# Half-sweeps of a graph network unrolled, with three buffers each for high and low parts instead of four and two

**Profiler page.** How to read it: one execution, slowest core, us unless ns; L and a number is a source line. 1 busy time by engine, 2 the same in 40 slices (tenths; PEclk the granted TensorE clock), 3 DMA queues, 4 the chain that set the end, 5 groups by cost and what they waited for, 6 DMA issues and landing times.

```text
span 1733.1 us, 19442 instructions
## 1 busy us (share of the span) xinstructions
PE 1624.4 (94%) x6714; PEld 1204.0 (69%) x6714; DVE 1368.5 (79%) x1168; ACT 1125.3 (65%) x1301; POOL 150.2 (9%) x200
## 2 busy tenths in 40 slices
PE   2299999999999999999999999999899999989998
PEld 2178677677878777778777787877676777744454
DVE  7788888888888888888888889887699999861132
ACT  6677977776777778877777677766565555532222
POOL 0000000000000000000000000000000100017775
PEclk9599999999999999999999999999899999999999
DMA  5199796898989798999888897979101221249887
GB/s 187 54 352 385 276 371 257 314 340 333 352 300 376 285 382 311 366 329 379 326 326 332 313 370 262 383 275 336 71 1 31 73 73 55 79 141 372 314 305 232
DMA packets 76301, 460.02 MB, mean 265 GB/s; under 512 B 9344, under 2 KB 19008, under 8 KB 22080
## 3 DMA queue, kind: packets, MB, share of 16 engines
q1 hardware_dynamic: 72128, 450.62, 70.5%
q0 software_dynamic: 4096, 8.40, 1.5%
HBM read 454.75 MB, written 4.19 MB: 265 GB/s over the span
## 4 chain that ended last, share of the span: by engine, by line
PE 65%; DVE 13%; ACT 6%; POOL 6%; DMA 5%; issue 4%; SPq 0%; POOLq 0%; ACTq 0%; DVEq 0%
PE ps L1322 49%; POOL operand L1195 6%; DVE lo L881 4%; PE ps L1260 3%; PE ps L1248 3%; PE ps L1250 3%; PE ps L1209 2%; PE ps L1249 2%; DMA raw<-adj_t 2%; PE ps L1251 2%; DVE sm L1102 2%; DVE sm L1100 2%; ACT hi L650 2%; DMA operand<-rows,sm 1%; ACT operand L568 1%
## 5 line engine op out<-in xcount | busy, mean ns | idle before, releaser
L881 DVE TENSOR_TENSOR lo<-raw,hi 128x2048 fp32r<-128x2048 f32 x349 | 798.4, 2290 | 149.6 <-PE ps L1322 108.6
L1322 PE MATMUL ps<-hi,split_x 128*128 128x512 f32 x2928 | 728.9, 391 | 0.0
L1322 PEld LDWEIGHTS ps<-hi,split_x 128*128 128x128 f32 x2928 | 552.0, 189 | 119.9
L650 ACT CAST hi<-raw 128x2048 fp32r<-128x2048 f32 x230 | 437.7, 1913 | 161.5 <-DMA raw<-adj_t 142.5
L1322 PE MATMUL ps<-lo,split_x 128*128 128x512 f32 x1464 | 412.8, 404 | 68.2 <-DVE split_x L1130 45.4
L1322 PEld LDWEIGHTS ps<-lo,split_x 128*128 128x128 f32 x1464 | 259.3, 189 | 163.8 <-issue 56.8
L647 ACT ACTIVATE hi<-raw 128x2048 fp32r<-128x2048 f32 x123 | 235.7, 1917 | 66.8 <-DMA raw<-adj 35.4
L1260 PE MATMUL ps<-raw,operand 128*128 128x512 f32 x472 | 210.2, 600 | 4.6 <-DMA raw<-adj_t 4.6
L1260 PEld LDWEIGHTS ps<-raw,operand 128*128 128x128 f32 x472 | 90.1, 193 | 111.3 <-issue 107.0
L1195 POOL DMA_INDIRECT operand<-rows,sm x128 | 124.2, 971 | 42.1 <-issue 37.2
L1174 POOL TENSOR_TENSOR pairs<-near_w 128x8 f32<-128x8 f32 x8 | 1.6, 202 | 1441.5 <-ACT near_w L723 1441.5
(11 more groups left out here) (212 smaller groups left out, 1270.5 us busy)
## 6 DMA issues: line engine op xcount, KB each, us to landing
raw<-adj_t SPq DMA_DIRECT2D x354, 1024.0 KB, 5.1
raw<-adj SPq DMA_DIRECT2D x64, 1024.0 KB, 5.0
kept<-adj_t SPq DMA_DIRECT2D x5, 1024.0 KB, 7.5
rows<-operand SPq DMA_DIRECT2D x8, 256.0 KB, 5.8
operand<-rows,sm POOLq DMA_INDIRECT x128, 4.9
out<-res SPq DMA_DIRECT2D x8, 256.0 KB, 4.5
weight_ident<-eye SPq DMA_DIRECT2D x1, 64.0 KB, 7.3
weight_ball<-w_ball_t SPq DMA_DIRECT2D x1, 64.0 KB, 4.1
```

Source lines behind the costliest of these rows:

```text
L650: nc.scalar.copy(hi[:, n % HI, :], tile).then_inc(hi_ready, 1)
L881: nc.vector.tensor_tensor(lo[:, n % LO, :], loaded(s, t), hi[:, n_hi % HI, :].bitcast(F32), ALU.subtract).then_inc(lo_ready, 1)
L1322: ins = nc.tensor.matmul(ps[:, 4 * half + b, :], w, tile[:, b * BANK:(b + 1) * BANK], start=(t == 0 and j == 0), stop=True, skip_group_che ...
```

**Starting point.**

| | before |
|---|---|
| median of three runs | 1739.96 us |
| the profiled execution | 1734.91 us, span 1733.1 us |
| granted clock of TensorE, mean | 0.98 of full |
| PE matmul busy | 1624.4 us (94%), 6714 matmuls |
| VectorE (DVE) busy | 1368.5 us (79%) |
| ScalarE (ACT) busy | 1125.3 us (65%) |
| DMA moved | 460.02 MB, mean 265 GB/s |
| chain that ended last | PE 65%, DVE 13%, ACT 6%, POOL 6%, DMA 5%, issue 4% |

**Reference program.**

```python
def reference(x, adj, ...):
    h = jnp.maximum(_layernorm(x, axis=-1), 0.0)
    x = x + _L0_gnn_ref(h, adj, ...)   # hyperbolic layer: adj @ xt once, with norms, tanh, artanh
    h = jnp.maximum(_layernorm(x, axis=-1), 0.0)
    x = x + _L1_gnn_ref(h, adj, ...)   # swish(adj @ x @ W + b), twice
    h = jnp.maximum(_layernorm(x, axis=-1), 0.0)
    x = x + _L2_gnn_ref(h, adj, ...)   # row-normalised A @ X @ W_in + (A.T) @ X @ W_out
    h = jnp.maximum(_layernorm(x, axis=-1), 0.0)
    x = x + _L3_gnn_ref(h, adj, ...)   # see below
    return x

def _L3_gnn_ref(x, A, W1, b1, W2, b2, sigma, k):
    def _lap_mul(A, x):
        d = 1.0 / jnp.sqrt(jnp.sum(A, axis=-1))
        return d[:, None] * (A @ (d[:, None] * x))
    z = jax.nn.leaky_relu(_lap_mul(A, x) @ W1 + b1, negative_slope=0.1)
    sq = jnp.sum(z * z, axis=-1)
    d2 = jnp.maximum(sq[:, None] + sq[None, :] - 2.0 * (z @ z.T), 0.0)
    S = jnp.exp(-jnp.sqrt(d2 + 1e-10) / (2.0 * sigma))
    S = jnp.where(ranks < k, S, 0.0)      # the 4 nearest of each row stay
    return _lap_mul(S + A, x) @ W2 + b2
```

**Modification.** The second 16 tiles of each half-sweep are written out too, so that no hardware loop is left, and all waits take their numbers from the tables of tiles. The two rings of buffers become one tensor `parts` of six buffers: three for `hi` (before: four) and three for `lo` (before: two). `zT` and `sq_row` take the first four and the last two of the six. ScalarE makes three high parts ahead of the first half-sweep instead of four. The epilogues keep their places.

```diff
-BODY = 8
-PEELED = 16
-LOOPS = (NK - PEELED) // BODY
-AHEAD_HI, AHEAD_LO = 4, 2
-RAW, HI, LO = 4, 4, 2
+AHEAD_HI, AHEAD_LO = 3, 2
+RAW, HI, LO = 4, 3, 3
...
-        hi = sb("hi", [P, HI, HALF], F32R)
-        lo = sb("lo", [P, LO, HALF], F32R)
+        parts = sb("parts", [P, HI + LO, HALF], F32R)
+        hi, lo = parts[:, 0:HI, :], parts[:, HI:HI + LO, :]
...
-        zT = hi[:, :, :].rearrange("p (a b) n -> p a (b n)", a=2)
-        sq_row = lo[:, :, :].rearrange("p a n -> p (a n)")
+        zT = parts[:, 0:4, :].rearrange("p (a b) n -> p a (b n)", a=2)
+        sq_row = parts[:, 4:6, :].rearrange("p a n -> p (a n)")
...
-        def slot_free(eng, s, t, i, no, tiles, depth):
+        def slot_free(eng, no, tiles, depth):
             if no >= depth:
-                before = tiles[no - depth] if t < PEELED else NK * s + t - depth
-                eng.wait_ge(tile_done, before + 1 + BODY * i)
+                eng.wait_ge(tile_done, tiles[no - depth] + 1)
...
-                sp.wait_ge(tile_done, lo_end[h] + 1)
+                sp.wait_ge(tile_done, lo_end[1 + h] + 1)
...
                 hi_part(0, 2)
-                hi_part(0, 3)
...
                 epi = Woven(epilogue(s + 1))
-                for t in range(PEELED):
+                for t in range(NK):
                     products(t)
                     epi.after(t)
                 epi.finish()
-                with pe.Fori(0, LOOPS) as i:
-                    for t in range(PEELED, PEELED + BODY):
-                        products(t, i)
```

More of the change, by code:

```diff
@@ L60 @@
 for _s in range(LAST):
-    assert all(t < PEELED - RAW - 1 for t in WHOLE[_s])
+    assert all(t < NK for t in WHOLE[_s])
 KINDS = ["enter", "none"] + [s[3] for s in SWEEPS]
@@ L309, in sink @@
         def sink(i):
-            return hi[:, i, :]
+            return parts[:, i, :]
         def flat2(buf):
@@ L387, in wait_operand, with wait_tile @@
             wait(eng, who, e, name)
-        def wait_tile(eng, s, t, i=0):
+        def wait_tile(eng, s, t):
             if (s, t) in last_no:
@@ L396, in wait_tile @@
                 r = ring_no[s, t]
-                eng.wait_ge(raw_in[r % RAW], 16 * (r // RAW + 1) + 16 * (BODY // RAW) * i)
+                eng.wait_ge(raw_in[r % RAW], 16 * (r // RAW + 1))
         def loaded(s, t):
@@ L482, in _, with load @@
                 src = {"T": adj_t, "A": adj}[mat]
-                def load(t, i=0):
+                def load(t):
                     r = ring_no[s, t]
                     if r >= RAW:
-                        before = tile_at[r - RAW] if t < PEELED else NK * s + t - RAW
+                        before = tile_at[r - RAW]
                         s_, t_ = before // NK, before % NK
                         if t_ in WHOLE[s_]:
-                            sp.wait_ge(tile_done, before + 1 + BODY * i)
+                            sp.wait_ge(tile_done, before + 1)
                         else:
-                            sp.wait_ge(lo_ready, lo_no[s_, t_] + 1 + BODY * i)
+                            sp.wait_ge(lo_ready, lo_no[s_, t_] + 1)
                     sp.dma_start(raw[:, r % RAW, :],
-                                 src[bass.ds((t + BODY * i) * P, P), half * HALF:(half + 1) * HALF]
+                                 src[t * P:(t + 1) * P, half * HALF:(half + 1) * HALF]
                                  ).then_inc(raw_in[r % RAW], 16)
-                for t in range(PEELED):
+                for t in range(NK):
                     if (s, t) in ring_no:
@@ L504, in _ @@
                                      ).then_inc(kept_in[half, t], 16)
-                with sp.Fori(0, LOOPS) as i:
-                    for t in range(PEELED, PEELED + BODY):
-                        load(t, i)
             loads = list(last_no)
@@ L637, in epilogue, with hi_part @@
                     yield from normalise(e, half_of(dst, half), "out", when)
-            def hi_part(s, t, i=0):
+            def hi_part(s, t):
                 mat, half, _, _ = SWEEPS[s]
                 n, tile = hi_no[s, t], loaded(s, t)
-                wait_tile(act, s, t, i)
-                slot_free(act, s, t, i, n, hi_tile, HI)
+                wait_tile(act, s, t)
+                slot_free(act, n, hi_tile, HI)
                 if s in SUMMED:
@@ L647, in hi_part @@
                     nc.scalar.activation(hi[:, n % HI, :], tile, ACT.Identity,
-                                         accum_out=sums[:, half, bass.ds(t + BODY * i, 1)]).then_inc(hi_ready, 1)
+                                         accum_out=sums[:, half, t:t + 1]).then_inc(hi_ready, 1)
                 else:
@@ L770, in _, with split_group @@
                     continue
-                def split_group(g, i=0):
-                    if GROUP * g < PEELED:
-                        wait_operand(act, s, g)
+                def split_group(g):
+                    wait_operand(act, s, g)
                     n = sx_no[s, g]
                     if n >= 2:
-                        before = sx_end[n - 2] if GROUP * g < PEELED else NK * s + GROUP * (g - 1)
-                        act.wait_ge(tile_done, before + BODY * i)
-                    nc.scalar.copy(split_x[:, n % 2, :, 0, :], operand[src][:, bass.ds(GROUP * g + BODY * i, GROUP), :]
+                        act.wait_ge(tile_done, sx_end[n - 2])
+                    nc.scalar.copy(split_x[:, n % 2, :, 0, :], operand[src][:, group_rows(g), :]
                                    ).then_inc(sx_hi, 1)
                 epi = Woven(epilogue(s + 1))
-                for t in range(PEELED):
+                for t in range(NK):
                     if (s, t // GROUP) in sx_no and t % GROUP == 0:
@@ L790, in _ @@
                 epi.finish()
[L791 to L796, removed]
             act.wait_ge(neg_done, 1)
@@ L874, in artanh, with lo_part @@
                 did(e, pre + "artanh", nc.vector.scalar_tensor_tensor(dst, w(19), 0.5, w(23), ALU.mult, ALU.add))
-            def lo_part(s, t, i=0):
+            def lo_part(s, t):
                 n, n_hi = lo_no[s, t], hi_no[s, t]
-                dve.wait_ge(hi_ready, n_hi + 1 + BODY * i)
-                slot_free(dve, s, t, i, n, lo_tile, LO)
+                dve.wait_ge(hi_ready, n_hi + 1)
+                slot_free(dve, n, lo_tile, LO)
                 nc.vector.tensor_tensor(lo[:, n % LO, :], loaded(s, t), hi[:, n_hi % HI, :].bitcast(F32), ALU.subtract
@@ L1125, in _, with split_group @@
                     continue
-                def split_group(g, i=0):
+                def split_group(g):
                     n = sx_no[s, g]
-                    dve.wait_ge(sx_hi, n + 1 + (BODY // GROUP) * i)
-                    nc.vector.tensor_tensor(split_x[:, n % 2, :, 1, :], operand[src][:, bass.ds(GROUP * g + BODY * i, GROUP), :],
+                    dve.wait_ge(sx_hi, n + 1)
+                    nc.vector.tensor_tensor(split_x[:, n % 2, :, 1, :], operand[src][:, group_rows(g), :],
                                             split_x[:, n % 2, :, 0, :].bitcast(F32), ALU.subtract).then_inc(sx_lo, 1)
                 epi = Woven(epilogue(s + 1))
-                for t in range(PEELED):
+                for t in range(NK):
                     if (s, t // GROUP) in sx_no and t % GROUP == 0:
@@ L1140, in _ @@
                 epi.finish()
[L1141 to L1145, removed]
             wait(dve, "a", LAST + 1, "z_sq")
@@ L1303, in _, with products @@
                     wait(pe, who, s, name)
-                def products(t, i=0):
+                def products(t):
                     if t in WHOLE[s]:
@@ L1313, in products @@
                         n = sx_no[s, t // GROUP]
-                        pe.wait_ge(sx_lo, n + 1 + (BODY // GROUP) * i)
-                        pe.wait_ge(hi_ready, hi_no[s, t] + 1 + BODY * i)
-                        pe.wait_ge(lo_ready, lo_no[s, t] + 1 + BODY * i)
+                        pe.wait_ge(sx_lo, n + 1)
+                        pe.wait_ge(hi_ready, hi_no[s, t] + 1)
+                        pe.wait_ge(lo_ready, lo_no[s, t] + 1)
                         x_hi, x_lo = split_x[:, n % 2, t % GROUP, 0, :], split_x[:, n % 2, t % GROUP, 1, :]
```

**Predicted.** The prediction took TensorE to set the pace in the half-sweeps, at 2.73 us a tile. From 1740 us it took 8.6, 3 and 7 us and added 7 for the high ring: 1728 us, range 1707 to 1750.

**After the run.** The kernel now needs 0.59% more time.

The changed kernel takes 1745.78 us (median of ten runs, 1740.86 to 1750.85), the kernel before 1736.16 us over ten runs beside it. The ratio is 1.0059 with a 95% interval of 1.0041 to 1.0077: about 10 us slower.

What follows compares the result with a forecast made beforehand.

Steps and rivals of the forecast that it cites:

- the sum: Whole kernel: 1740 - 8.6 - 3 - 7 + 7 = 1728 us.
- Unrolling by itself gives nothing: Half-sweep loops: the rhythm repeats across the back edge with no gap, so unrolling alone should give nothing.
- Low parts had set the pace in the loops: Looped tiles: with two low buffers VectorE waits for TensorE, an excess of 0.045 us a tile over 2.73.
- 8.6 us in the looped tiles and 3 us in later ones: Third low buffer: 192 looped tiles save 0.045 us each, 8.6 us, and later unlooped tiles about 3 us more.
- the 11.6 us of the sum: Third low buffer: the gains of 8.6 us in looped tiles and about 3 us in later unlooped tiles, taken together.
- 7 us of TensorE's 22.8 us of idle time: Half-sweep starts with woven epilogues: some 7 us of TensorE's idle time should go as VectorE's extra operations find room.
- The price of the ring of three high parts: Half-sweeps: three high buffers leave 0.7 us instead of 3.4, so ScalarE's extra passes partly reach TensorE, costing 7 us.
- The way named for the other side: High ring: 11 epilogues each lose about 1.5 us more on ScalarE's passes and late loads, loops give nothing: 1756 us.

**Why the prediction was wrong.**

1728 us was predicted, with 1707 to 1750 as the range; 1745.78 was measured. The time lies inside the range, but on the other side of the kernel before: 12 us faster was predicted (counted from 1740, the median of three runs), 10 us slower was measured (against 1736.16 over ten). That the range still holds it is due to its width of 43 us and not to the sum.

The main cause of the outcome: the fourth high buffer given up costs 7 to 8 us, and the third low buffer brings nothing at full loads, because late loads take back the 11 us that it is worth when loads are quick. With the half-sweeps unrolled and the buffers left at four high and two low the kernel took 1736.7 us (ratio 0.9999). With only the fourth high buffer taken away it took 1745.0 us (1.0041). With the third low buffer added to that, which is the changed kernel, it took 1745.8 us (1.0059).

- Unrolling by itself gives nothing: right, 0.9999. The Trainium skill (Runtime: NRT & Kernel Launch, section Instruction fetch mechanics) says that a taken branch whose target lies outside the two pages of instructions at hand forces a fetch of it, and names this as one reason why kernels prefer full unrolling. Here removing the loops gave no time that can be measured.
- Low parts had set the pace in the loops, 2.775 us a tile where TensorE alone needs 2.73: right as mechanism. With three low buffers four quiet tiles took 10.88 us, where the first half-sweep before, from which the sum was made, had 11.10. Over all twelve half-sweeps the median of the looped groups before was 11.0, so about 0.13 us on 48 groups, or 6 us (an estimate), was to be had there and not 8.6. The Trainium skill (Perfetto Trace Analysis, section Identifying Performance Opportunities) says that the same gap repeating on the engine that should be saturated can mean too few buffers. The recurring 0.05 us a tile bears this out: it went with the third low buffer.
- That this would shorten the kernel by 8.6 us in the looped tiles and 3 us in later ones: wrong, and the first step that failed. The sum priced the third low buffer on TensorE and VectorE alone and put the loads at nothing. In the two traces tiles 16 to 31 of the half-sweeps, the looped ones, took 0.6 us more than before. At 2.72 us a tile a load of 1.05 MB has to arrive every 2.72 us, or 385 GB/s. The changed kernel did reach that, 386 GB/s over 40 us of the first half-sweep, but with the DMA engines busy all the time, so nothing is left to make up for a load that comes late. A stretch of half-sweep 8 had 349 GB/s where the kernel before had 382, landings of 7.4 us instead of 5.0, and TensorE idle behind late loads. With the loads of eight half-sweeps halved the third low buffer was worth 11 us (ratio 1.0050 without it, 0.9987 with it, each within 0.0020); with full loads nothing that shows (1.0041 and 1.0059). Against two low buffers in unrolled code the 11.6 us of the sum are thus about what it is worth when loads are quick.
- That VectorE's extra operations would find room and give back 7 us of TensorE's 22.8 us of idle time where the epilogues are: wrong, the second step that failed. That idle time (before the split products, without the 45.4 us of the start) grew to 33.7 us, and with the halved loads it was still 30.2. The densest groups did not become shorter: tiles 12 to 19 of half-sweep 10 took 25.1 us before, 26.5 with three high and two low buffers, and 26.7 with the third low buffer added. There the limit was ScalarE and not the low parts. Over all tiles 0 to 15 the third low buffer saved 2.4 us at full loads and 4.8 with halved ones, in one trace each, which is about the 3 us that the sum had set down for quiet tiles there and leaves little for the 7.
- The price of the ring of three high parts, 7 us through ScalarE's passes: right in cause, and in size at full loads, 0.42% or 7 to 8 us; with the loads halved it was 12 us (0.9981 with four and two, 1.0050 with three and two). In tiles 12 to 15 of six half-sweeps a pass of 1.65 us (four operations that normalise the next half-sweep's operand) stands between two casts of 1.91 us, so ScalarE makes a high part every 3.35 us while TensorE takes one every 2.78. The fourth buffer held a lead that covered about half of this. With three of every four of these operations left out, a pass of 0.49 us instead of 1.65, the kernel with three high and two low buffers took 1734.3 us (0.9984) instead of 1745.0. That run ties the loss to the passes, though it also holds a gain that four buffers would have had too, of a size that no run shows.
- The way named for the other side, late loads and ScalarE's passes against the high ring with loops that give nothing, 1756 us, was the true one in kind, smaller in size: the kernel became 10 us slower where that sentence had 16. In the traces the looped tiles gave nothing (0.6 us more), and tiles 0 to 15, with the epilogues, took 5.8 us more. Both halves could be read from the trace before: loads at 382 GB/s with the DMA engines busy for 99.7% of the time, and ScalarE with 1.91 us of cast and 1.79 of pass for one tile.

What stays open: why the loads slow down. In the changed kernel they take longer to land (6.4 and 6.9 us, before 5.1 and 5.0), and yet in the stretch with the late loads fewer bytes arrive. Idle DMA engines are only a part of it: 349 GB/s at a busy share of 94.7% would be 369 at 100%, an estimate, against 383 (382 at 99.7%) in the kernel before. Why the same loads cost the engines more time there, and how much of the loss is that and how much is one late load that nothing makes up for, was not separated. In one trace each the late loads also struck in different half-sweeps. Four high and three low buffers together were not tried.

**What to carry to other kernels.**

When a ring is widened so that the engines can go faster, compare the new pace with what the loads deliver: where the DMA engines are already busy all the time, the loads may follow a pace 2% quicker while nothing disturbs them, but they can't catch up after a delay, and the wait moves to them. Buffers between two engines are worth what they hold in store for the densest stretch: count, for each engine, the work between two tiles where the epilogue is woven in (here 3.35 us against 2.78), not the mean over the sweep. Two changes of opposite sign in one edit are best timed apart, since their sum says nothing about either.

**What the runs showed of the hardware that was not expected.**

Turning twelve hardware loops of two turns on each of four engines into straight code changed the time by less than the interval (0.9999, 0.9988 to 1.0010), with 54 packets of instruction loads in the page of that unrolled kernel and 45 in that of the kernel before.

Loads of 1 MiB took 6.4 and 6.9 us to land with three high and three low buffers, 5.5 and 5.4 with three and two, 5.5 and 5.8 with four and two unrolled, and 5.1 and 5.0 in the kernel before, for the same bytes. The third low buffer alone added about 1 to 1.5 us. In the stretch with the late loads the rate was 349 GB/s where the kernel before had 382, while in the first half-sweep the same kernel moved 386 GB/s for 40 us.
